# The last late K group inside the first S^T step, another order of the exponential tiles, and tiles 4 to 6 of the last norm apart from tile 7

**Profile.** One profiled execution on the slowest core, in us unless ns is written; L12 is line 12 of the kernel. 1 busy time (PEld: TensorE's weight loads), 2 busy tenths in 40 slices (PEclk: granted clock), 3 DMA queues, 4 the chain that ended last, 5 costly groups with the idle time before them and its releaser, 6 DMA issues.

```text
span 3406.4 us, 49227 instructions; the slowest of 8 cores (3376.6 to 3406.4 us)
## 1 busy us (share of the span) xinstructions
PE 3332.9 (98%) x15952; PEld 1530.3 (45%) x15952; DVE 1655.4 (49%) x2412; ACT 1088.9 (32%) x1916; POOL 428.0 (13%) x674
## 2 busy tenths in 40 slices
PE   7999999999999999999999999999999999999998
PEld 3444444444444444444444444444444444444443
DVE  2226688888885544444443333135454444333313
ACT  1223677777778422111111111022211111111101
POOL 1000022221112311000000000111100000000010
PEclk9999799999999999999999999999999999999999
DMA  9532022211112854466676455955446566645492
GB/s 163 105 91 95 20 71 83 55 34 34 25 27 56 219 98 78 74 109 108 109 164 127 86 99 88 202 81 124 76 68 120 97 122 142 141 88 98 87 182 71
DMA packets 140798, 333.56 MB, mean 98 GB/s; under 512 B 14279, under 2 KB 68680, under 8 KB 136716
## 3 DMA queue, kind: packets, MB, share of 16 engines
q0 software_dynamic: 89120, 213.79, 39.0%
q1 hardware_dynamic: 51436, 116.62, 10.7%
HBM read 479.20 MB, written 56.62 MB: 157 GB/s over the span
## 4 chain that ended last, share of the span: by engine, by line
PE 92%; DMA 3%; DVE 2%; issue 1%; ACT 1%; POOL 0%; DVEq 0%; ACTq 0%; SPq 0%; POOLq 0%
PE ps L637 44%; PE ps L666 13%; PE ps L573 7%; PE ps L538 7%; PE ps L512 7%; PE ps L487 6%; PE ps L739 4%; PE ps L587 1%; DMA Tb<-T_scr 1%; PE ps L497 1%; DVE Mparts L989 1%; DMA xb<-x_blk 1%; PE ps L725 1%; ACT PT L786 1%; PE ps L746 1%
## 5 line engine op out<-in xcount | busy, mean ns | idle before, releaser
L637 PE MATMUL ps<-Tb,ring 128*128 128x512 bf16 x4096 | 910.9, 380 | 11.9 <-DMA Tb<-T_scr 8.3
L637 PEld LDWEIGHTS ps<-Tb,ring 128*128 128x128 bf16 x4096 | 401.7, 98 | 499.9 <-issue 20.8
L786 ACT ACTIVATE PT<-ps 128x512 bf16<-128x512 f32 (+1 forms) x1088 | 570.9, 584 | 163.4 <-PE ps L538 132.4
L989 DVE TENSOR_REDUCE Mparts<-ps 128x1 f32<-128x1024 f32 x384 | 460.4, 1220 | 77.8 <-PE ps L573 71.1
L666 PE MATMUL ps<-x2fm_p,ring 128*128 128x512 bf16 x2048 | 443.0, 379 | 0.0
L538 PE MATMUL ps<-Qh,Kh 68*128 68x512 bf16 (+7 forms) x1280 | 351.8, 349 | 9.9 <-ACT PT L786 7.0
L573 PE MATMUL ps<-Kh,Qh 68*128 68x512 bf16 (+1 forms) x1152 | 344.9, 376 | 7.2 <-DVE Mparts L989 6.5
L637 PE MATMUL ps<-Rb,ring 128*128 128x512 bf16 x1536 | 342.0, 379 | 0.0
L637 PE MATMUL ps<-Ra,ring 128*128 128x512 bf16 x1536 | 342.0, 379 | 0.0
L512 PE MATMUL ps<-PT,V_all 128*65 128x512 bf16 (+12 forms) x1280 | 331.6, 350 | 3.2 <-ACT yst L807 1.2
L1225 DVE TENSOR_TENSOR u_t<-ps,p_t 128x512 f32<-128x512 f32 x64 | 44.3, 692 | 571.0 <-ACT p_t L893 571.0
(11 more groups left out here) (156 smaller groups left out, 2637.6 us busy)
## 6 DMA issues: line engine op xcount, KB each, us to landing
ring<-h1q POOLq DMA_DIRECT2D x128, 512.0 KB, 7.9
ring<-h2q POOLq DMA_DIRECT2D x128, 512.0 KB, 6.4
ring<-w1q POOLq DMA_DIRECT2D x64, 256.0 KB, 4.3
ring<-w2q POOLq DMA_DIRECT2D x64, 256.0 KB, 5.1
ring<-w3T POOLq DMA_DIRECT2D x32, 512.0 KB, 14.1
T_scr<-tst SPq DMA_DIRECT2D x30, 512.0 KB, 9.3
Tb<-T_scr SPq DMA_DIRECT2D x8, 1920.0 KB, 22.3
K_scr<-kst SPq DMA_DIRECT2D x16, 512.0 KB, 3.4
```

Of the source, the lines that this page charges most:

```text
L637: mm = e.matmul(bank(b), w[:, c, :], xT[:, c, :], start=(first and c == 0), stop=(c == 15), skip_group_check=not first)
L786: e.activation(PT[ti % NPT][:, q0:512], bank(4 + ti % 3, off=q0, n=512 - q0), ACT.Exp).then_inc(pt_ok, 1)
L989: e.reduce_max(Mparts[:, j, chn:chn + 1], bank(2 * (g % 2), n=width), axis=AX.X).then_inc(p1_red, 1)
```

**Starting point.**

| what | value |
|---|---|
| time, three runs | 3402.0 us median (3396.24 to 3462.57) |
| the profiled execution: its own time / its span | 3408.03 us / 3406.4 us |
| cores in that execution | 3376.6 to 3406.4 us |
| TensorE (PE) busy | 3332.9 us, 98% |
| VectorE (DVE) / ScalarE (ACT) busy | 1655.4 us, 49% / 1088.9 us, 32% |
| PE on the chain that ended last | 92% |
| exponentials L786 | 1088 of 584 ns on average |
| PE's idle time ahead of L538, of which for exponentials | 9.9 us, 7.0 us |
| PE's idle time ahead of L573, of which for L989 | 7.2 us, 6.5 us |

**Task.**

```python
B, T, C, H, D, HID = 4, 4096, 1024, 16, 64, 4096
def attn(x):
    q, k, v = split(x @ W_attn + b_attn)              # heads of 64
    att = q @ k.T / sqrt(D) / temperature + slope[h] * (key_pos - query_pos)
    att = where(key_pos <= query_pos, att, -inf)
    return softmax(att) @ v @ W_proj + b_proj
def ffn(x):                                           # ternary weights, a scale for each output row
    h = silu(x @ w1.T * s1) * (x @ w2.T * s2)         # 1024 -> 4096
    h = gelu(h @ h1.T * t1)                           # 4096 -> 4096
    h = gelu(h @ h2.T * t2)                           # 4096 -> 4096
    return h @ w3.T * s3                              # 4096 -> 1024
x = layernorm(x + attn(x))
x = layernorm(x + ffn(x))
```

**Patch.** Of the 28 late groups, 27 are issued before step LAG instead of 28: `late` gives one less from step 2 on. The last one is issued in step LAG itself, on TensorE behind the first S^T tile and ahead of the first pass's step, and it is evicted behind the first exponential; the store that needs it may then come at step LAG + 1. The eight PT tiles stay in the same 8 KB, but tiles used one after the other lie 2 KB apart instead of 1 KB. In the final norm of the second half, tiles 4 to 6 get their statistics and square root before tile 7 is evicted, and tile 7 gets its own afterwards; the rows of tiles 4 and 5 are written between these steps.

```diff
--- before.py
+++ after.py
@@ -60,8 +60,8 @@
     if g == 0:
         return 0
     if g <= 40:
-        return 2 + 20 * g // 40
-    return min(NLATE, 24 + g - 41)
+        return 2 + 19 * g // 40
+    return min(NLATE, 23 + g - 41)
 
 
 KQ_GROUPS = [group for group in QKV if group[0] != "V"]
@@ -294,7 +294,8 @@
     bv_bc = at("bv_bc", 200 * KB, [128, C], F32)
     Kh = [at(f"Kh{i}", (80 + 8 * i) * KB, [68, T], BF16) for i in range(3)]
     Qh = [at(f"Qh{i}", (168, 172, 200)[i] * KB, [68, NT], BF16) for i in range(3)]
-    PT = [at(f"PT{i}", (112 + i) * KB, [128, 512], BF16) for i in range(NPT)]
+    PT = [at(f"PT{i}", (112 + (0, 2, 4, 6, 1, 3, 5, 7)[i]) * KB, [128, 512], BF16)
+          for i in range(NPT)]
     Rb_t = at("Rb_t", 120 * KB, [128, NT], F32)
     y_sb = at("y_sb", 128 * KB, [128, 8, NT], BF16)
     yst = [at(f"yst{i}", (192 + 2 * i) * KB, [128, 512], F32) for i in range(3)]
@@ -548,6 +549,8 @@
                         mm = e.matmul(bank(b, off=tiles[0][2], n=64), id_bf[:], m2_sb[:, 0],
                                       start=False, stop=True)
                     mm.then_inc(st_mm, 1)
+            if g == LAG:
+                late_group(NLATE - 1)
             if g % NP1 == 1 and 1 <= g // NP1 <= H:
                 h = g // NP1 - 1
                 e.wait_ge(m_ok, h + 1)
@@ -785,6 +788,8 @@
                         e.wait_ge(pv_mm, ti - NPT + 1)
                     e.activation(PT[ti % NPT][:, q0:512], bank(4 + ti % 3, off=q0, n=512 - q0),
                                  ACT.Exp).then_inc(pt_ok, 1)
+            if g == LAG:
+                keep(NQKV - 1)
             if g % NP1 == 1 and g > NP1 and g // NP1 <= H:
                 h = g // NP1 - 1
                 e.wait_ge(mt_mm, h + 1)
@@ -838,6 +843,8 @@
                              accum_out=lnst2[:, col:col + 1]).then_inc(sq2, 1)
                 if p == 1 and nh == 1 and t == 4:
                     root(0, 4, 6)
+                if p == 1 and nh == 1 and t == 6:
+                    root(4, 7, 7)
 
         def root(a, b, k):
             e.wait_ge(var_ok, k)
@@ -930,7 +937,7 @@
                     e.copy(zb[:, t, 512 * nh:512 * nh + 512], bank(t)).then_inc(za, 1)
                 if p == 1 or nh == 0:
                     squares(p, nh)
-        root(4, 8, 7)
+        root(7, 8, 8)
 
     def dve(e):
         n = Tally()
@@ -1267,9 +1274,13 @@
                 norm_rows((0, 1))
             if t == 6:
                 norm_rows((2, 3))
-        norm_stats(1, 4, 8, 32)
-        norm_scale(4, 8, 7)
-        norm_rows(range(4, 8))
+                norm_stats(1, 4, 7, 31)
+        norm_scale(4, 7, 7)
+        norm_rows((4,))
+        norm_stats(1, 7, 8, 32)
+        norm_rows((5,))
+        norm_scale(7, 8, 8)
+        norm_rows((6, 7))
 
     def pool(e):
         for c in range(8):
@@ -1527,7 +1538,7 @@
                 e.wait_ge(p1_mm, NP1 * (h + 1))
                 e.dma_start(out=Qh[h % 3][64:65, :],
                             in_=mrow[:]).then_inc(head_in[h % 3], 16)
-            if g <= LAG:
+            if g <= LAG + 1:
                 for n in range(NLATE // 4):
                     if late(g) >= 4 * n + 4 > late(g - 1 if g else 0):
                         store_quad(NEARLY_QUADS + n)
```

**After the run.** The kernel needs nearly the same time, 0.49% less.

| | before | after |
|---|---|---|
| median of all runs of this comparison | 3399.32 us (6 runs) | 3407.99 us (6 runs) |
| lowest | 3394.15 us | 3380.58 us |
| ratio, 95% interval | | 0.9951 [0.9935, 0.9968] |
| cores of the profiled execution | 3376.6 to 3406.4 us | 3374.9 to 3378.9 us |

In some executions of either kernel the cores of one die run at a lower clock throughout; the medians hold such runs and the ratio leaves them out. What the ratio counts lies from 3394.2 to 3402.0 us before (four runs) and from 3380.6 to 3381.8 us after (three). By the ratio the change takes 0.49% off, about 16 us, where I had forecast 1.4 us.

The account below looks back on a forecast made before the run. TensorE was taken to bound the kernel nearly everywhere. Minus 1.1 us for the closed gap, minus 0.3 us at the end and nothing for the tile order summed to minus 1.4 us: 3400.6 us, range 3393 to 3407 us.

Parts of the forecast that it names:

- TensorE bounds the kernel: Nearly everywhere in the kernel: TensorE is busy for 98% of the span and makes up 92% of the chain of waits.
- The gap should close: minus 1.1 us, on the path: At the first S^T step: the moved group of eight matmuls fills TensorE's 1.12 us idle time, minus 1.1 us.
- the work stays the same: Late group moved into the idle time at the first S^T step: 1.89 us of matmuls, the same work as before.
- The end: Final norm and stores: VectorE finishes 1.0 us later, last store lands earlier; minus 0.3 us, from minus 0.6 to plus 1.0.
- The new order of the exponential tiles: Order of the eight exponential tiles: changes no size and no visible wait; given nothing.
- The range of 3393 to 3407 us: Whole kernel's time: range around the predicted 3400.6 us, with chance 0.98 of staying within 2%.

**Why the prediction was wrong.**

The main cause of the result: before, TensorE idles for 1.12 us beside the first tile of transposed scores, and on some of the eight cores its clock is then halved for 10 to 55 us. The metric is the slowest core, so the worst of them sets the time. In the profiled execution that was core 3: 55 us at 1.2 GHz, 160 matmuls where a core at full clock passes 297, and a span of 3406.4 us beside 3376.6 to 3384.2 us for the others. The moved group of matmuls closes that idle time, and in that stretch all eight cores stay at full clock (spans of 3374.9 to 3378.9 us). Four more kernels bear it out. With the group moved alone the kernel takes 0.9956 of the time before, the change as a whole 0.9951. With the other two parts alone it takes 0.9995 [0.9977, 1.0013]. With the group left in place and the idle time filled with five useless matmuls it takes 0.9965 [0.9952, 0.9979], though no work is saved. With 1.44 us of idle time put back into the changed kernel it took 3404.7 and 3408.2 us, and four cores fell in the profiled one. Counted over profiled cores, the clock fell in that stretch on 9 of 24 with the idle time (3, 2 and 4 of 8) and on none of 24 without it. Over the whole run, 51 of 152 cores of the kernel before, run beside these, had a mean clock of 0.994 or less, none of 48 with the group moved alone, and 1 of 80 with the idle time filled.

Point by point:

- "TensorE bounds the kernel": right. The failure is in what I took its time to depend on.
- "The gap should close: minus 1.1 us, on the path" (the idle time of 1.12 us ahead of the first pass's matmuls): this is the step that failed, and most of all in what it priced. The gap did close, but I counted it at its own length, and its length was the small part of its cost: 1.1 us beside 27.5 us on the slowest core of the profiled execution, and about 15 us by the ratio with the group moved alone. The evidence was in front of me. The page of before has a 7 among the 9s of the granted clock in the slice that begins at 340 us, and the list of cores has one that is 22 us longer than the next, at 0.988 where the others have 0.994 to 0.997. I priced neither. Busy time by stretch on core 3, beside that of another core, has the halved clock, 2 us behind the very idle time that I was summing.
- The same term was also off as idle time: the waits on VectorE in the whole stretch fell from 2.2 to 1.7 us, not by 1.1, because dealing one group less early on opened a wait of 1.05 us near 282 us. I had said that the work stays the same and had not followed the new deal through the early steps.
- The end: I had VectorE finish 1.0 us later and the last store land about 0.3 us earlier (the times that I worked out, 3406.2 against 3406.4 us, make it 0.2). VectorE finished 0.5 us later, mostly since tile 7 was pushed back 1.2 us and not 1.4, and the next operation started 1.25 us after the start of a single tile's statistics (3370.74 to 3371.99), not 1.40. The end came 0.6 us earlier (0.4 to 1.0 us between any core of before and any of after): from VectorE's last operation to the end it is 3.6 us where it was 4.7. The mechanism held: the stores are spread over more time, and the median one lands in 2.8 us where it took 3.2.
- The new order of the exponential tiles: given nothing, and the kernel with it and the split norm but without the moved group shows nothing (the 0.9995 above). One exponential takes 585 ns on average after, 584 before.
- The range of 3393 to 3407 us was built round the median of before and its scatter. The scatter was for the most part itself the effect: with the group moved alone, six runs lie within 2 us (3382.1 to 3384.0), while the kernel before goes from 3387 to 3407 us on the same chip.

The Trainium skill, page "TensorE: Matmul & The Clock Gate", section "A second HAM failure mode: psum-queue depth-cycling", tells of a kernel where TensorE idles briefly between groups of matmuls, often enough for the clock gate to go back and forth between half and full rate. The traces here agree on the kind of event, a short wait for a PSUM bank and then 1.2 GHz, but here it was a single wait of 1.12 us, with a fall behind it on 3 of 8 cores, and the low clock then lasted up to 55 us.

What stays open is why the place matters. The wait of 1.05 us near 282 us, among matmuls of 256 and 512 columns, was followed by no fall on any of the eight cores of the changed kernel, while the one of 1.12 us beside narrow matmuls (64 to 256 columns for the masks and the diagonal) was on 3 of 8. Length alone does not decide it: a wait of 1.62 us near 2480 us, between long rows of 512-column matmuls, was followed by no fall on sixteen cores, and one of 1.97 us near 1365 us by falls of only 3 to 4 us, on 6 of sixteen. The neighbours may be the reason; no run varied them. Nor is it shown why one core fell for 10 us and another for 55.

**What to carry to other kernels.**

Before pricing an idle time of TensorE at its length, look at the granted clock behind it on every core, not on one: here an idle time of 1.1 us cost the slowest core about ten times that or more, while one of 1.6 us elsewhere in the same kernel cost no more than its length. On a kernel of several cores the spread of the cores and the scatter from run to run are part of the profile; a core that stands apart, or a single digit of the clock line that is lower, names a place to read by stretch, core by core. And where the clock falls behind an idle time that can't be filled with work, useless matmuls into a bank that is overwritten next can be worth their while: five of them took 0.35% off here.

**What the hardware showed that I had not expected.**

- The clock fell 1.5 to 2 us after an idle time of only 1.12 us, with TensorE busy all the while in between, and stayed at 1.2 GHz for about 10 us on cores 2 and 4 and 55 us on core 3 of the same execution, though TensorE was 100% busy at the low clock (54.94 of 55 us).
- The same program and the same idle time left the other five cores at full clock: what happens behind such an idle time differs from core to core and from run to run, and a kernel whose time is its slowest core draws eight times.
- How long TensorE idles does not by itself say what follows: 1.62 us between rows of 512-column matmuls had no fall behind it on any of sixteen cores, 1.97 us had one of 3 to 4 us on 6 of sixteen, and 1.12 us ahead of narrow matmuls one of 10 to 55 us on 3 of 8.
